# Attention steps in another order with the shift one step later, and one fetch of expert numbers for both products

### What does this kernel compute?

```python
x = x + _L0_gnn_ref(_layernorm(x), adj, W, a)      # x is 128 graphs x 128 nodes x 128
x = x + _L0_ffn_ref(_layernorm(x), gate_w, gate_b, w1, w2, w3)

# _L0_gnn_ref
Wh = h @ W
e = leaky(Wh @ a1 [:, :, None] + Wh @ a2 [:, None, :])
attention = softmax(where(adj == 0, -inf, e))
return attention @ Wh

# _L0_ffn_ref: 16 experts, the best two of each token
top_probs, top_idx = top_k(softmax(x @ gate_w + gate_b), 2)
hidden = silu(x @ w1[e]) * (x @ w2[e])
expert_out = hidden @ w3[e]
```

### What does the change do?

In the attention stage VectorE's shift gets a lag of 1 where it had 0, and stands in the first half of the list instead of at its end; the lists of all engines are put in another order, and on the queue of SyncE the input load gets lag 1, the second load 2 (it was 5) and the store 14 (it was 7). In the experts stage the up products and the down products had a cache of registers each, filled with 8 numbers every four steps. Now one `fetch` at the head of the list reads 14 numbers at the first of eight steps and 8 at the fifth, and both products read the same registers; the table has ten zeros ahead of it.

```diff
 # attention, SyncE
-steps(sp, [(0, load_a), (5, load_d), (7, store)], NG, ring=8)
+steps(sp, [(1, load_a), (14, store), (2, load_d)], NG, ring=8)
 # attention, POOL
-steps(pool, [(9, scatter), (0, root_a, 0, DL), (6, split_weights, 0, 8), (0, root_both, DL, NG), (0, root_d, NG, NG + DL), (11, scattered)], NG, ring=8)
+steps(pool, [(9, scatter), (6, split_weights, 0, 8), (0, root_a, 0, DL), (0, root_both, DL, NG), (11, scattered), (0, root_d, NG, NG + DL)], NG, ring=8)
 # attention, VectorE
-steps(dve, [(5, add_d), (8, logits), (8, top_values), (5, stats_of(nc, vt, xo, a_avu, stats2, a_x1, a_st2, ring=8)), (3, leaky), (3, row_max), (8, top_experts), (5, moments(nc, vt, stats2, a_st2, mv_d, a_x1, ring=8)), (8, onehots), (0, stats_a), (3, negate), (0, moments(nc, vt, stats, a_st, mv_a, a_stats, ring=8)), (0, shift_a, 0, DL), (8, pick_rank), (4, inverse_sum), (8, sum_rank), (8, keep_top), (8, index), (0, shift_both, DL, NG), (0, shift_d, NG, NG + DL)], NG, ring=8)
+steps(dve, [(5, add_d), (0, stats_a), (1, shift_d, NG, NG + DL), (8, logits), (5, stats_of(nc, vt, xo, a_avu, stats2, a_x1, a_st2, ring=8)), (1, shift_both, DL, NG), (8, top_values), (3, leaky), (1, shift_a, 0, DL), (8, top_experts), (3, row_max), (8, onehots), (0, moments(nc, vt, stats, a_st, mv_a, a_stats, ring=8)), (3, negate), (5, moments(nc, vt, stats2, a_st2, mv_d, a_x1, ring=8)), (8, pick_rank), (8, sum_rank), (8, keep_top), (4, inverse_sum), (8, index)], NG, ring=8)
 # attention, ScalarE
-steps(act, [(3, raw), (1, norm_a), (4, attT_d), (6, norm_d), (2, wh_b), (3, exp_c), (5, split_weights, 0, 8), (6, xnT_d), (1, xnT_a)], NG, ring=8)
+steps(act, [(3, raw), (4, attT_d), (6, norm_d), (2, wh_b), (1, norm_a), (3, exp_c), (5, split_weights, 0, 8), (1, xnT_a), (6, xnT_d)], NG, ring=8)
 # attention, TensorE
-steps(pe, [(8, gate_e), (7, tr_e), (2, tr_a), (4, att_c), (2, wh_b), (4, av_d), (8, rank)], NG, ring=8)
+steps(pe, [(8, gate_e), (2, tr_a), (7, tr_e), (4, att_c), (2, wh_b), (4, av_d), (8, rank)], NG, ring=8)
 # experts, TensorE
-up_cache, down_cache = [], []
+held = {}
+BACK = 5
+def fetch(q, r):
+    if r % 4 == 0:
+        first, n = (-BACK, BACK + 2) if r == 0 else (2, 4)
+        got = load_indices(nc, tile_expert[0:1, bass.ds(EX0 + (at8(q, 0) + first) * TE, n * TE)], E0)
+        held.update({first + k: got[k * TE:(k + 1) * TE] for k in range(n)})
+def experts_of(r, lag):
+    return held[(r + lag) % 8 - lag]
 # in up
-    experts = four_steps(up_cache, 2, q, r, tile_expert, load)[(r + 2) % 4 * TE:]
+    experts = experts_of(r, 2)
 # in down
-    experts = four_steps(down_cache, 5, q, r, tile_expert, load)[(r + 5) % 4 * TE:]
+    experts = experts_of(r, BACK)
-steps(pe, [(5, down), (0, tr_second, HG, EG), (4, tr_hid), (0, tr_first, 0, HG), (2, up)], EG, ring=8)
+steps(pe, [(0, fetch, 0, EG + BACK), (BACK, down), (0, tr_second, HG, EG), (4, tr_hid), (0, tr_first, 0, HG), (2, up)], EG, ring=8)
```

More of the change, by code:

```diff
@@ L26 @@
 DL = 5
+EX0 = 10
 ROWS = (E0 + 1) * REGION
@@ L359, in build @@
         w12_hi, w12_lo, w3_s = sb("w12_hi", [P, E0, 2 * HID], F32R), sb("w12_lo", [P, E0, 2 * HID], F32R), sb("w3_s", [P, E0, HID // P, P])
-        tile_expert, tile_row, pad_row = sb("tile_expert", [1, 2 * TP + 8], I32), sb("tile_row", [1, 2 * TP + 8], I32), sb("pad_row", [1, 2, E0], I32)
+        tile_expert, tile_row, pad_row = sb("tile_expert", [1, EX0 + 2 * TP + 24], I32), sb("tile_row", [1, 2 * TP + 8], I32), sb("pad_row", [1, 2, E0], I32)
         top = sb("top", [P, BATCH, 2])
@@ L836, in _ @@
                 v.tensor_scalar(first_tile[:, 1, :], count[0:1, 0:TP], float(-P), float(REGION - P), ALU.mult, ALU.add)
-                v.memset(tile_expert[:, 2 * TP:], 0)
+                v.memset(tile_expert[:, 0:EX0], 0)
+                v.memset(tile_expert[:, EX0 + 2 * TP:], 0)
                 link.then(v.memset(tile_row[:, 2 * TP:], 0))
@@ L854, in _ @@
                 for k in range(2):
-                    v.tensor_scalar(tile_expert[:, k * TP:(k + 1) * TP], psum[1 + 2 * k][0:1, 0:TP], float(E0 - 1), None, ALU.min)
+                    v.tensor_scalar(tile_expert[:, EX0 + k * TP:EX0 + (k + 1) * TP], psum[1 + 2 * k][0:1, 0:TP], float(E0 - 1), None, ALU.min)
                     last = v.scalar_tensor_tensor(tile_row[:, k * TP:(k + 1) * TP], psum[1 + 2 * k][0:1, 256:256 + TP], float(P),
@@ L956, in _ @@
                     pe.sem_inc(s, CREDIT)
-                up_cache, down_cache = [], []
-                def load(row):
-                    return load_indices(nc, row, E0)
+                held = {}
[7 more added lines that the diff above has]
+                    return held[(r + lag) % 8 - lag]
                 def tr_first(q, r):
```

### Where does the old version spend its time?

The page is one execution under the profiler, slowest core; times in us unless marked ns, Lnnn a source line. Parts: engine busy times, 40 slices in busy tenths (PEclk is TensorE's granted clock), DMA queues, the critical chain, the costliest instruction groups (busy, mean ns, idle before and its releaser), DMA issues. The chain is left out here.

```text
span 1535.7 us, 34109 instructions
## 1 busy us (share of the span) xinstructions
PE 1097.1 (71%) x7597; PEld 915.4 (60%) x7598; DVE 918.0 (60%) x4087; ACT 815.0 (53%) x2068; POOL 881.5 (57%) x962
## 2 busy tenths in 40 slices
PE   2777887784198988899999974999999972553100
PEld 1566676664077776787888863777778762543100
DVE  3588677784276665667777764789888760002222
ACT  0777676772044544565555533788878731553200
POOL 1357565667175666405555566767777471037776
PEclk9788889995599999999999996999999955555555
DMA  5333333321467666655555414544433103779744
GB/s 193 116 97 90 105 111 111 104 94 60 115 176 194 185 184 179 182 167 162 167 167 170 140 57 139 169 132 134 134 108 101 52 31 71 135 158 202 183 125 118
DMA packets 232340, 204.32 MB, mean 133 GB/s; under 512 B 93348, under 2 KB 174248, under 8 KB 231976
## 3 DMA queue, kind: packets, MB, share of 16 engines
q1 hardware_dynamic: 173576, 144.45, 33.4%
q0 software_dynamic: 25088, 44.09, 9.7%
q10 hardware_dynamic: 33568, 14.68, 4.1%
HBM read 89.74 MB, written 104.99 MB: 127 GB/s over the span
## 5 line engine op out<-in xcount | busy, mean ns | idle before, releaser
L942 POOL DMA_INDIRECT y_d<-yo,y_row x144 | 137.9, 957 | 139.8 <-DVE y_row L1101 70.0
L1687 POOL DMA_INDIRECT ye<-yb_d,slot x128 | 127.8, 998 | 125.4 <-DMA yb_d<-yb_s 86.7
L1008 PEld LDWEIGHTS bank<-w_s,hidT 128*128 128x128 f32 x1152 | 147.5, 191 | 63.9 <-issue 54.8
L1008 PE MATMUL bank<-w_s,hidT 128*128 x1152 | 155.8, 278 | 37.6 <-issue 33.8
L926 POOL DMA_INDIRECT xe_d<-x1s,ix x128 | 127.7, 998 | 57.2 <-issue 29.8
L1304 POOL DMA_INDIRECT sorted_d<-sx,slot x128 | 124.7, 974 | 60.9 <-issue 34.2
L1039 ACT ACTIVATE gate<-bank 128x256 f32<-128x256 f32 x288 | 94.8, 381 | 120.3 <-PE bank L988 95.0
L1082 DVE COPY hidT<-bank 128x512 f32<-128x512 f32 x144 | 99.5, 691 | 90.1 <-PE bank L997 85.5
L1752 DVE TENSOR_TENSOR oe<-ye,rows_b 128x512 f32<-128x512 bf16 x32 | 22.3, 696 | 218.7 <-DMA ye<-yb_d,slot 218.7
L1297 POOL DMA_INDIRECT yg<-y_d,slot x128 | 125.5, 981 | 45.6 <-issue 36.0
L479 POOL DMA_INDIRECT xe_d<-xn,ix x128 | 127.2, 994 | 39.2 <-issue 37.0
(11 more groups left out here) (257 smaller groups left out, 3033.2 us busy)
## 6 DMA issues: line engine op xcount, KB each, us to landing
xg<-xe_d SPq DMA_DIRECT2D x288, 66.0 KB
y_d<-yo SPq DMA_DIRECT2D x72, 128.0 KB
sorted_d<-zeros SPq DMA_DIRECT2D x32, 288.0 KB
xa<-in_xt_dram SPq DMA_DIRECT2D x32, 256.0 KB
xd<-in_xt_dram SPq DMA_DIRECT2D x32, 256.0 KB
x_d<-xo SPq DMA_DIRECT2D x32, 256.0 KB
x1s<-x_d SPq DMA_DIRECT2D x32, 256.0 KB
sgn_d<-sg SPq DMA_DIRECT2D x32, 256.0 KB
```

Source lines behind the costliest of these rows:

```text
L942: pool.indirect_dma_start(y2_d, bass.IndirectOffsetOnAxis(ap=y_row[:, r, k:k + 1], axis=0), yo[:, r, k, :], None).then_inc(y2_sc[r], 16)
L1008: last = mm(by[:, k * P:(k + 1) * P], hidT[:, r % 4, k, c * P:(c + 1) * P], w3_s[:, bass.ds(experts[k], 1), c, :].rearrange("p a c -> p (a ...
L1687: pool.indirect_dma_start(ye[:, t % 8, j, :], None, yb_d, bass.IndirectOffsetOnAxis(ap=slot1[:, t * G + j:t * G + j + 1], axis=0)).then_in ...
```

### How fast was the old version?

| what | value |
|---|---|
| time, median of 3 runs | 1529.62 us (1528.5 to 1532.3) |
| time of the profiled execution | 1537.5 us |
| its span in the trace | 1535.7 us |
| PE / DVE / ACT / POOL busy | 71% / 60% / 53% / 57% of the span |
| attention stage, by VectorE's operations | about 37 to 375 us |
| experts stage | about 415 to 920 us |

### Faster or slower?

The edit saved 4.1% of the run time.

The kernel after took 1468.27 us (median of 4 runs, 1466.15 to 1472.77); the kernel before 1530.96 us beside it. The ratio is 0.9587, with a 95% interval of 0.9568 to 0.9607. The time lies just under the range that was given.

What follows compares the result with a forecast made beforehand. The prediction took VectorE's in-order list, 10.0 us a step, to bound attention and TensorE the experts. From 1529.6 us it took 35 for attention and 7 for the experts, giving 1488 us, range 1472 to 1514.

Steps and rivals of the forecast that it cites:

- The main cause: Attention: VectorE's shift, last in its list, waits 1.3 us a step for POOL's root; removing this from 27 steps gives about 35 us.
- a loss to TensorE: Attention: TensorE takes up a little of the gain, so 1.2 us a step is kept, or 32 us.
- a gain of the partial steps: Attention: the partial steps at the start of the stage bring a few us more, put at +3.
- TensorE's wait for the one-hots: Attention: 37.9 us in 21 waits, held a consequence of VectorE's late list; TensorE has 1.8 us a step of slack there.
- the price of a register load: Experts: time goes half with batches, half with values; a third goes, 1 us per eight steps in 18 rounds, counted as 7.
- The way to the other side: Attention: the store, 14 steps behind, lands late; with it and the ranks VectorE waits longer, for 1542 us; slower 0.09.

### Why was the prediction right in its direction and too small in its size?

The forecast was 1488 us, 43 us less than before; measured were 1468.3 us, 63 us less. Of that attention brought 46 us (35 forecast) and the experts 14.5 us (7 forecast), both by the device times of a kernel with the new attention and the experts of before; the 2 us left over are within the noise.

**The main cause is the one that was named.** In attention VectorE stood idle in every step for another engine's result: before, six steps of 9.40 us had 7.3 us of VectorE's work and 2.1 us of idle time each, most of it the shift at the end of its list, waiting for POOL's root (47.8 us in 36 waits over the stage; 2.2 us in 2 waits after). ScalarE has as much work in those steps (43.2 us in six, VectorE 43.8), but was kept by VectorE: 12.1 us of them it waited for VectorE's row maxima. With the shift moved one step back and nothing else changed, attention ended 32.8 us earlier, and the whole took 0.977 of the time before, 35 us less. The forecast for this term was 35 us: the wait of 1.3 us in each of 27 full steps, with a loss to TensorE and a gain of the partial steps that were put at 3 us each and cancelled.

**The step that failed in attention: the other lists were taken for bookkeeping.** The forecast gave the new orders of the other engines, the rest of VectorE's order and the new lags no term at all. Attention gained 46 us and not 35: with the shift alone a step is 8.07 us, with all lists 7.68. With all lists new but the shift at its old place attention still ended 21.7 us earlier than before, so the two overlap: 33 and 22 us alone, 46 together. VectorE's list alone in its new order ended attention at 356.1 us, no better than the shift alone at 356.2. What the traces show of the rest is that with the shift alone ScalarE, whose old list meets the shift early, waited for it 39.8 us in the input norm, and TensorE waited 4.6 us in six steps for the copy of the transposed attention that ScalarE makes behind that norm. With all lists new ScalarE still waits for the shift (22.5 us in its second norm, over the stage), but that copy comes first, and TensorE waits for it in none of the six steps. That this is how the lists bring the other 11 us is argued from these waits; which of the lists matters most was not tried.

**TensorE's wait for the one-hots.** The forecast counted 1.8 us a step of slack there, of which the gain would eat a little. The wait went from 37.9 us in 220 us to 29.4 in 200, so a little was eaten.

**The step that failed in the experts: the price of a register load.** The forecast put the price half on the number of batches and half on the number of values, came to 1 us per eight steps, 18 us in all, and then marked that down to 7. The experts gained 14.5 us by the device times and 18 in the traces. Two things were wrong. The size: eight steps of the second half went from 26.3 to 24.9 us, 1.4 us and not 1, so that the second half alone gave 13 us; the first half, where TensorE is not alone the limit, gave about 4. And the rule: a load's time grows with its numbers, but what a number costs is set by the address where the load starts, for which the forecast had no term. Between 700 and 820 us of all traces, loads that started at a multiple of 16 bytes from the table's start took about 70 to 130 ns a number, those that started 8 bytes off 250 to 320. The kernel before had two long loads (down) and two quick ones (up) of 8 numbers per eight steps; the kernel after has one long one of 8 and one quick one of 14. That the new batches fell so was luck. Moving the table by two numbers, with the same loads, cost 43 us; starting both loads on 16 bytes gave 12.6 us more than the change did.

Two pages bear on these loads. The Trainium skill, in "DMA: Bandwidth & Descriptors", section "Latency and other measured facts", gives a floor of about 600 ns for such a load. The traces go below it, with 521 ns for SyncE's loads of 8 numbers in the kernel after, so here the measurement decides. The Trainium skill, in "Runtime: NRT & Kernel Launch", section "Instruction fetch mechanics", puts a register at about 200 ns, which that page says of loads from HBM. Here, from a table on chip, it was either 70 to 130 or 250 to 320, so for these loads the measurement decides.

**The way to the other side** that was named, the store 14 steps behind holding up the next sum, does not occur: there is one wait of 0.4 us in 200 us. The store landed 3.3 us after its issue (median), within a step of 7.7 us.

**Range and chances.** The direction was right, and the time lies 4 us under the range of 1472 to 1514: the sum had the one wait right, no term for what lies next to it, and half of what the experts gave.

### What carries over to other kernels?

Where one engine's in-order list sets the step, move an entry that waits for another engine one step back, behind work that is ready. Here that alone gave 35 us. Then look at who waits for the moved entry, and at what stands behind that reader in its own list: all lists in a new order gave 46 us, 11 more, though which of them did it was not taken apart. In the new order VectorE and ScalarE each work 93% of a step (42.8 and 42.9 of 46.1 us in six steps), so more would have to come off both.

Before counting register loads, look at the address each starts at. Pad a table of 4-byte numbers so that every batch starts where the quick ones did here, at a multiple of 16 bytes, even if it reads some numbers twice: here 24 numbers in two such batches made the kernel 12.6 us faster than 22 with one batch 8 bytes off.

### What did the runs show of the hardware that was not expected?

- In one kernel a load of registers from a table on chip took 1.18 us for 16 numbers that start at a multiple of 16 bytes, and 4.77 us for 16 that start 8 bytes off. With the table moved by two numbers the load of 14 went from 1.41 to 4.00 us and that of 8 from 2.31 to 0.99. The offsets are counted from the table's start; 0, 16 and 48 modulo 64 were quick, 8, 24 and 56 were not. Starts 4 or 12 bytes off were not tried, and what in the chip makes the difference is open.
- TensorE can run ahead of such a load by only so much. A load of 0.91 us cost it nothing, one of 2.3 us cost 0.8 us of its time, and 4.0 us left an idle gap of 2.88 us.
- VectorE stood still twice in the attention stage, eight steps apart, before the first entry of its list: 3.49 and 3.15 us before, 3.34 us both times after, with nothing in the profile that it waits for. Each time it stands just behind the branch that takes its loop round; where the loop ends the gap is 0.2 us. The cause is open.
